# Last graph attention in one stage with its edges: masked counts, and factors of sources summed by PE

## The chip, the cores and the metric

One core of a Trainium2 chip runs the whole network as one program. The metric is the device time of one execution in microseconds (us). Engines are TensorE (PE, with PEld for its weight loads), VectorE (DVE), ScalarE (ACT), GpSimd (POOL) and SyncE (SP), which here only issues DMAs. Each runs its own instructions in order; semaphores join them.

## What is computed

Four blocks of a convolution and a mixture of experts. The change lies in the last one, a graph attention over 1024 nodes and 262144 edges that gates four experts:

```python
h = (x_flat @ W_gat).reshape(M, HEADS, NUM_EXPERTS)          # 4 heads x 4
a_src, a_dst = (h * att_src).sum(-1), (h * att_dst).sum(-1)
e = leaky_relu(a_src[src] + a_dst[dst], negative_slope=0.2)
ee = exp(e - segment_max(e, dst)[dst])
alpha = ee / (segment_sum(ee, dst)[dst] + 1e-16)
agg = segment_sum(h[src] * alpha, dst) + b_gat
scores = layernorm(agg).reshape(M, HEADS, NUM_EXPERTS).mean(1)
out = sum over the 2 best experts of softmax(scores) * (gelu(x @ W1 + b1) @ W2 + b2)
```

## The kernel before

A node pair can have several edges, so the graph is held as `countT`, a matrix of counts: source on the partition (8 blocks of 128), target on the free axis (1024). `l3_stage` runs two blocks of code, one after the other, all engines joining between them.

`l3_edges` (L2127) normalizes the tokens (`norm_*`), multiplies them by `wg`, and builds the counts in 8 segments of 128 sources. For each segment DVE writes one-hot rows (`hot`, L2189 to L2194: one `hot_t`, then six `hot_s`), PE multiplies them in `segment(s)` (an `eye` matmul for each half, 12 fp16 matmuls, and for the last segment also 16 fp32 ones for `last_row`), and ACT copies the bank to `countT` (`take`, L2387). The banks of two segments alternate; `free` lets `hot(s)` start when PE is done with segment s-2. Between segments DVE runs `heads` (the heads' a_src and a_dst, after hot(1)), `widest` (after hot(2)) and `first_window` (after hot(3)), each answering a small PE product. PE and ACT put the first four expert products `up`/`gelu` behind segments 3 to 6 and the last four behind segment 7. POOL clips each segment of counts to a `link` of 0 or 1 (L2178, 14 passes). After the last segment a loop over windows of 304 in a_src (one turn here) finds a bound `top` of each target's largest score: ACT exp, 64 small PE products, ACT log, DVE.

`l3_attend` (L2442) sets up rows over targets: 8 transposes and 16 products with `pick16` (L2515) are copied by ACT to `plain` and by DVE to `slope`. PE then computes the experts' second layer: 8 bias products of one row (L2521) and 32 products of 64 columns (L2526), each of two instructions. The main loop has 32 units, one for each source block and head, of 128x1024 elements in a ring of 8 buffers: ACT `above` (a Relu, L2564), DVE `smaller` (L2612), ACT exp (L2568), DVE `weigh` (times the counts, L2618), PE two products with 32 columns of the head (L2537), which add up in two PSUM banks. `above` waits through `acc` until PE has done the unit that held its buffer. After the loop, copies, 8 transposes, and a serial tail of small DVE operations (from `rden`, L2643): normalization, the two best experts, their weighing, transposes, and two output DMAs.

Of the kernel before, what the change touches and what calls it, by code (L numbers as in the profile page):

```python
# [2123 lines left out]
ROUND, MOST_WINDOWS = float(1 << 23), 32768.0  # L2124


def l3_edges(nc, m, w, codes, countT, r):  # L2127
# [4 lines left out]
    with ExitStack() as ctx:  # L2132
        sb = lambda name, shape, dt=F32: ctx.enter_context(nc.sbuf_tensor("l3e_" + name, shape, dt))
# [9 lines left out]
        lift = sb("lift", [P, 1])
        below, inside, raised = sb("below", [P, NB, HEADS3]), sb("inside", [P, NB, HEADS3]), sb("raised", [P, NB, HEADS3])
        share = sb("share", [P, NB, HEADS3], BF16)
        none, summed, log = sb("none", [P, NB, HEADS3]), sb("summed", [P, NB, HEADS3]), sb("log", [P, NB, HEADS3])
        small = [P, NB, HEADS3]
        S = lambda name: m.sem("l3e_" + name)
        block = ctx.enter_context(nc.Block())
        loops = lambda s, h: eye[:, T - P - s * P + h * HALF:T - P - s * P + (h + 1) * HALF]  # L2150
        by_head = lambda x: x.unsqueeze(1).broadcast_to(small)
        up_bank = lambda q: 4 + q % 2 if q < 4 else q
        sums = m.PS[:, 0, 0:NB * HEADS3].rearrange("p (n h) -> p n h", n=NB)

        @block.sync
        def _(sp):
# [666 lines left out]
```

## Time and profile before

| | |
|---|---|
| device time, median of 3 | 746.05 us (742.27 to 746.83) |
| span of the profiled execution | 743.8 us |
| its last stage from the norm's start (565.7) to the end | 178 us |
| PE, DVE, ACT, POOL busy | 77%, 67%, 51%, 37% of the span |

Busy shares are over the whole program; what bounds a stretch is read from that stretch. A matmul's recorded end is modelled and lies behind the start of the next one, so the pace of a run of matmuls is its length over their number. An instruction of DVE may likewise be recorded until after the next has begun; its pace is the distance of the starts. PEclk is the granted TensorE clock, 1.00 being 2.4 GHz and 0.50 being 1.2 GHz.

### The profile page before, as it was taken

The numbers are of one execution on the slowest core, as the hardware profiler recorded it, in microseconds if no ns is written. First come the engines' busy times: TensorE is split into PE (matmuls) and PEld (weight loads), VectorE is DVE, ScalarE is ACT, GpSimd is POOL, SyncE is SP. The second block draws the span as 40 slices with busy tenths as digits, with TensorE's granted clock in tenths as the row PEclk, the third lists the DMA queues.
The fourth block names the chain that finished last, engine by engine and source line by source line (L and its number), as shares of the span: only waits on it lengthen the run. The fifth ranks groups of instructions, "written<-read, shape, count | busy, mean of one in ns | idle before, by whom it ended". The sixth has DMA issues, their size and how long they took to land. (4 is left out here: it accounts for less than half of the span.)

```text
span 743.8 us, 8292 instructions
## 1 busy us (share of the span) xinstructions
PE 575.0 (77%) x2465; PEld 346.0 (47%) x2465; DVE 501.3 (67%) x1240; ACT 379.0 (51%) x570; POOL 276.7 (37%) x218
## 2 busy tenths in 40 slices
PE   4665679999997579573997764899595997988881
PEld 1555557777775467252443433434344334731110
DVE  2782576777676573478864885754396984949986
ACT  3102657788885363171545862471131336759851
POOL 4999166788886200111003961500102671000000
PEclk9998689999999689877899786797597897579995
DMA  3442000000000330221100003000200000000000
GB/s 101 111 135 53 1 1 1 0 2 1 0 1 0 84 35 1 62 99 56 33 1 0 2 2 86 0 1 1 67 0 28 1 1 8 1 0 0 0 0 15
DMA packets 18516, 18.44 MB, mean 25 GB/s; under 512 B 10954, under 2 KB 14347, under 8 KB 18088
## 3 DMA queue, kind: packets, MB, share of 16 engines
q1 hardware_dynamic: 18472, 17.93, 9.2%
q8 instruction: 19, 0.31, 0.2%
q14 instruction: 25, 0.20, 0.1%
HBM read 17.02 MB, written 0.26 MB: 23 GB/s over the span
## 5 line engine op out<-in xcount | busy, mean ns | idle before, releaser
L646 POOL TENSOR_TENSOR l0f_hid_lo<-l0f_hid,l0f_hid_hi 114x512 fp32r<-114x512 f32 (+1 forms) x75 | 98.0, 1316 | 48.4 <-ACT l0f_hid_hi L728 47.6
L824 DVE TENSOR_TENSOR l0f_hid<-l0f_silu,PS 114x512 f32<-114x512 f32 x96 | 65.6, 686 | 41.6 <-ACT l0f_silu L745 40.5
L682 PE MATMUL PS<-l0f_xs,l0w_hi 128*114 128x512 f32 x192 | 78.4, 408 | 0.0
L682 PE MATMUL PS<-l0f_xs,l0w_lo 128*114 128x512 f32 x192 | 77.3, 403 | 0.0
L745 ACT ACTIVATE l0f_silu<-PS 114x512 f32<-114x512 f32 x96 | 57.7, 602 | 31.6 <-PE PS L682 30.7
L2537 PE MATMUL PS<-l3f_ring,l3f_slots 128*32 128x512 f32 x128 | 54.9, 648 | 13.0 <-DVE l3f_ring L2618 13.0
L728 ACT CAST l0f_hid_hi<-l0f_hid 114x512 fp32r<-114x512 f32 x96 | 59.1, 616 | 2.9 <-DVE l0f_hid L824 2.3
L1331 POOL TENSOR_TENSOR l2c_den<-l2c_far,l2c_den 128x1024 f32<-128x1024 f32 x16 | 37.3, 2364 | 51.6 <-ACT l2c_den L1489 51.6
L2618 DVE SCALAR_TENSOR_TENSOR l3f_ring<-l3f_ring,l_countT 128x1024 f32<-128x1024 f32 x32 | 39.0, 1225 | 10.5 <-ACT l3f_ring L2568 10.5
L2564 ACT ACTIVATE l3f_ring<-l3r_plain,l3r_neg 128x1024 f32<-128x1024 f32 x32 | 36.0, 1134 | 12.0 <-PE PS L2537 11.9
L2612 DVE SCALAR_TENSOR_TENSOR l3f_ring<-l3f_slope,l3r_low,l3f_ring 128x1024 f32<-128x1024 f32 x32 | 40.9, 1284 | 0.4 <-ACT l3f_ring L2564 0.4
L682 PEld LDWEIGHTS PS<-l0f_xs,l0w_hi 128*114 128x114 f32 x192 | 34.8, 181 | 12.3 <-issue 2.6
L682 PEld LDWEIGHTS PS<-l0f_xs,l0w_lo 128*114 128x114 f32 x192 | 35.0, 182 | 10.5
L697 PE MATMUL PS<-l0f_hid_lo,l0w_w2p 114*128 114x512 f32 x96 | 38.2, 398 | 0.9 <-DVE l0f_hid_lo L829 0.5
L697 PE MATMUL PS<-l0f_hid_hi,l0w_w2p 114*128 114x512 f32 x96 | 38.4, 400 | 0.0
L2568 ACT ACTIVATE l3f_ring<-l3f_ring 128x1024 f32<-128x1024 f32 x32 | 33.6, 1049 | 7.6 <-DVE l3f_ring L2612 7.6
L174 PE MATMUL PS<-ident,Xn 128*64 128x128 f32 x48 | 11.5, 420 | 33.4 <-DVE Xn L111 33.4
L2537 PEld LDWEIGHTS PS<-l3f_ring,l3f_slots 128*32 128x32 f32 x128 | 10.8, 116 | 56.3 <-issue 28.7
L1340 PE MATMUL PS<-l2c_xp,l2c_wqkv 128*128 128x512 f32 x72 | 33.4, 617 | 0.8 <-ACT l2c_xp L129 0.8
L2178 POOL TENSOR_SCALAR l3e_link<-l_countT 128x512 bf16<-128x512 f32 x14 | 27.0, 1949 | 14.7 <-ACT l_countT L2387 14.6
L923 PE MATMUL PS<-l1c_vrow,l1c_pos_w 112*128 112x256 f32 x112 | 27.7, 410 | 4.5 <-DMA l1c_vrow<-l1c_vimg 4.5
L923 PEld LDWEIGHTS PS<-l1c_vrow,l1c_pos_w 112*128 112x128 f32 x112 | 22.7, 204 | 10.0 <-issue 5.7
(576 smaller groups left out, 1301.7 us busy)
## 6 DMA issues: line engine op xcount, KB each, us to landing
l0w_raw<-in_l_w SPq DMA_DIRECT2D x32, 170.5 KB, 3.1
l3k_edge<-in_edges SPq DMA_DIRECT2D x2, 1024.0 KB
l2c_wqkv<-in_l_wqkv SPq DMA_DIRECT2D x3, 384.0 KB, 4.7
l0w_w<-in_l_w SPq DMA_DIRECT2D x8, 142.5 KB
l2f_raw<-in_l_w SPq DMA_DIRECT2D x2, 512.0 KB, 5.6
l1c_pos_w<-in_l_pos_w SPq DMA_DIRECT2D x1, 784.0 KB, 5.1
l1c_vrow<-l1c_vimg SPq DMA_DIRECT2D x7, 88.0 KB, 3.6
l1f_raw<-in_l_w SPq DMA_DIRECT2D x2, 256.0 KB
```

The costliest lines, as they stand in the source:

```text
L646: g.tensor_tensor(hid_lo[0:k, q % HIDS, :], hid[0:k, q % HIDS, :], hid_hi[0:k, q % HIDS, :], ALU.subtract).then_inc(S("low_pool"), 1)
L682: last = t.matmul(m.PS[0:k, (one, two)[z], :], half[:, e, z, a:a + k], xs[:, h * HALF:(h + 1) * HALF], start=(half is ew.hi), stop=(half i ...
L697: last = t.matmul(m.PS[:, h, :], ew.w2p[0:k, e, j, :], x[0:k, q % HIDS, :], start=(j == 0 and x is hid_hi), stop=(j == NJ - 1 and x is hid ...
L728: a.copy(hid_hi[0:k, q % HIDS, :], hid[0:k, q % HIDS, :]).then_inc(S("hid_hi"), 1)
L745: a.activation(silu[0:k, q % RING0, :], m.PS[0:k, banks(r)[0], :], ACT.Silu).then_inc(S("silu"), 1)
L824: v.tensor_tensor(hid[0:k, at % HIDS, :], silu[0:k, at % RING0, :], m.PS[0:k, two, :], ALU.mult).then_inc(S("free"), 1)
L923: last = t.matmul(m.PS[:, 4 + c, (b % 2) * N:(b % 2 + 1) * N], pos_w[:, dx, g, :], vrow[:, b, :, dx:dx + WW], start=(dx == 0), stop=(dx == ...
L1331: g_.tensor_tensor(den[:, u % R], heads(far, u), den[:, u % R], ALU.subtract).then_inc(S("exponent"), 1)
L2537: last = t.matmul(m.PS[rows, f, :], slots[:, u // HEADS3, head(u), :], buffer(u)[:, f * HALF:(f + 1) * HALF], start=False, stop=True, skip ...
L2564: a.activation(buffer(u), plain[:, head(u), :], ACT.Relu, bias=neg[:, block_of(i, u), head(u)]).then_inc(S("above"), 1)
L2612: v.scalar_tensor_tensor(out=buffer(u), in0=slope[:, head(u), :], scalar=low[:, block_of(i, u), head(u)], in1=buffer(u), op0=ALU.add, op1= ...
L2618: v.scalar_tensor_tensor(out=buffer(u), in0=buffer(u), scalar=1.0, in1=counts_of(i, u), op0=ALU.min, op1=ALU.mult).then_inc(S("weighed"), 1)
```

## The change

`l3_edges` and `l3_attend` become one block, `l3_graph`. The window loop, `link`, `top`, `plain`, `slope`, Relu, `smaller`, the big exp and `weigh` are gone. A target's score depends on a source only through exp(a_src) or exp(0.2 a_src), by the sign of a_src + a_dst. So DVE makes one pass for each block and head: the count where a_dst > -a_src, else 0 (`rows` holds -a_dst along the targets). PE multiplies the masked counts by `V`: h and 1, times exponential factors of the source, in three pieces of 112 of its range and one for the slope branch. `Vc` times the unmasked counts gives the slope branch's total, from which the masked part is taken off. A chain of 14 DVE steps and one small exp weighs five sums for each target and head. A group of pieces spans 336; a loop over groups takes as many as the range of a_src needs.

The order changes too. `heads`, `widest` and the range follow hot(0), hot(1) and hot(2). PE takes two `up` before segment 0 and two after each of segments 0 to 2, the transposes for `rows` after 0, the products for `rows` (two fp32 instructions each, 4 rows) after 3 and 4, and the experts' second layer (`down`, as L2521 and L2526) after 5, 6 and 7. ACT's exp of the factors follows `take(7)`; POOL then writes V and Vc. From `rden` on the tail is as before.

```diff
-UPS_AT = {s: (s - 3,) for s in range(3, 7)}
-LATE_UPS = range(4, 8)
-SHRINK, WINDOW, LIFT, SLACK = 0.25, 304.0, 36.0, 1.0
+SPAN, SPANS, LIFT = 112.0, 3, 40.0
+PIECES = SPANS + 1
+REACH = SPAN * SPANS
...
+            for dst, src in ((w1, "l3_fw1"), (b1, "l3_fb1")):
                 sp.dma_start(dst[:], w[src]).then_inc(S("up_w"), 16)
+            sp.dma_start(pick4[:], w["pick4"]).then_inc(S("picks"), 16)
+            for dst, src in ((w2[:], w["l3_fw2"]), (b2[:], w["l3_fb2"].unsqueeze(0))):
+                sp.dma_start(dst, src).then_inc(S("down_w"), 16)
...
-            for s in range(SEGS - 1):
-                for h in range(2):
-                    half = slice(h * HALF, (h + 1) * HALF)
-                    g.wait_ge(S("count"), 2 * s + h + 1)
-                    g.tensor_scalar(link[:, s, half], countT[:, s, half], 1.0, None, ALU.min).then_inc(S("link"), 1)
...
+                for p in range(PIECES):
+                    step.go_on(g.tensor_scalar(under[:, :, p], flat(below), tops[:, p:p + 1], None, ALU.is_le))
+                step.go_on(g.tensor_tensor(factor[:], wide(flat(below)), by_piece(upper[:]), ALU.subtract))
...
+                g.wait_ge(S("exp"), i + 1)
+                step.go_on(g.tensor_tensor(factor[:], factor[:], inside[:], ALU.mult))
+                settled(i, 9)
+                step.go_on(g.tensor_tensor(V[:, :, :, 0:PIECES * (E3 + 1)].rearrange("p n h (w e) -> p (n h) w e", w=PIECES),
+                                           hf[:].rearrange("p n h e -> p (n h) e").unsqueeze(2).broadcast_to(pieces + [E3 + 1]),
+                                           factor[:].unsqueeze(3).broadcast_to(pieces + [E3 + 1]), ALU.mult))
+                settled(i, 10)
...
+                g.wait_ge(S("cleared"), i + 1)
+                step.go_on(g.tensor_tensor(shift[:, :, 0:PIECES], wide(flat(far)), by_piece(upper[:]), ALU.add))
+                settled(i, 12)
...
+            between = {0: heads, 1: widest, 2: range_of}
...
-            W = v.value_load(windows[0:1, 0:1], min_val=1, max_val=int(MOST_WINDOWS))
-            for h in range(2):
-                half = slice(h * HALF, (h + 1) * HALF)
-                v.wait_ge(S("count"), 2 * (SEGS - 1) + h + 1)
-                v.tensor_scalar(link[:, SEGS - 1, half], countT[:, SEGS - 1, half], 1.0, None, ALU.min).then_inc(S("last_link"), 1)
-            step = Chain(S("window"))
-            with v.Fori(0, W) as i:
-                step.base = 7 * i
-                v.wait_ge(S("raised"), i + 1)
-                v.tensor_tensor(share[:], raised[:], inside[:], ALU.mult).then_inc(S("share"), 1)
-                v.wait_ge(S("linked"), i + 1)
-                step.go_on(v.tensor_scalar(none[:], sums, 0.0, -BIG, ALU.is_equal, ALU.mult))
...
+            G = v.value_load(groups[0:1, 0:1], min_val=1, max_val=int(MOST_GROUPS))
+            v.wait_ge(S("row_copied"), 2 * HEADS3)
...
+            with v.Fori(0, G) as i:
+                step.base = 14 * i
+                v.sem_inc(S("cleared"), 1)
+                for b in range(NB):
+                    v.wait_ge(S("count"), 2 * (b + 1))
+                    v.wait_ge(S("acc"), NB * i + (b + 1))
+                    for h in range(HEADS3):
+                        v.scalar_tensor_tensor(out=buffer(b, h), in0=rows[:, h, :], scalar=ad[:, b, h:h + 1], in1=countT[:, b, :],
+                                               op0=ALU.is_lt, op1=ALU.mult).then_inc(S("masked"), 1)
+                v.wait_ge(S("acc"), NB * i + (NB + 2))
+                v.tensor_copy(aggT[:, HALF:T], m.PS[:, 1, :]).then_inc(S("aggT1"), 1)
+                v.wait_ge(S("allC"), i + 1)
+                v.wait_ge(S("factors"), 16 * i + 14)
+                v.wait_ge(S("turned"), i + 1)
+                step.go_on(v.tensor_copy(den[:, :, 0:SPANS], sums[:, :, E3:SPANS * (E3 + 1):E3 + 1]))
+                step(v, v.tensor_tensor(rest[:, :, 0, :], allC[:], sums[:, :, SPANS * (E3 + 1):PIECES * (E3 + 1)], ALU.subtract))
+                step(v, v.tensor_copy(den[:, :, SPANS:], rest[:, :, :, E3]))
...
+                step(v, v.tensor_scalar(peak80[:], peak[:], 80.0, None, ALU.add))
+                step(v, v.tensor_tensor(score5[:], shift[:], over(peak80[:], five), ALU.min))
+                v.tensor_tensor(score5[:], score5[:], over(peak[:], five), ALU.subtract).then_inc(S("scored"), 1)
+                v.wait_ge(S("weights"), i + 1)
+                step.go_on(v.tensor_tensor(weighed[:, :, 0:SPANS, :], sums[:, :, 0:SPANS * (E3 + 1)].rearrange("p m (w e) -> p m w e", w=SPANS),
+                                           score5[:, :, 0:SPANS].unsqueeze(3).broadcast_to([P, NB * HEADS3, SPANS, E3 + 1]), ALU.mult))
+                step.go_on(v.tensor_copy(shift[:, :, PIECES:], peak[:].unsqueeze(2)))
+                step(v, v.tensor_tensor(weighed[:, :, SPANS:, :], rest[:],
+                                        score5[:, :, SPANS:].unsqueeze(3).broadcast_to([P, NB * HEADS3, 2, E3 + 1]), ALU.mult))
+                v.tensor_reduce(rest[:, :, 1, :], weighed[:].rearrange("p m w e -> p m e w"), AX.X, ALU.add).then_inc(S("merged"), 1)
+                v.wait_ge(S("merged"), i + 1)
...
+            def turn_lead():
+                t.wait_ge(S("negd"), 1)
+                for j in range(NB):
+                    last = t.transpose(m.PS[0:HEADS3, 6 + j // 4, (j % 4) * P:(j % 4 + 1) * P], negd[:, j, :], m.ident[:])
...
+                t.matmul(m.PS[:, wide_bank(q), :], pick4[:, h, :], adT[:, f * HALF:(f + 1) * HALF], start=True, stop=True).then_inc(S("row_wide"), 1)
 
...
+            def between(s):
+                if s == 0:
+                    turn_lead()
+                    up(2)
+                    up(3)
+                if s == 1:
+                    turn_ends()
+                    up(4)
+                    up(5)
+                if s == 2:
+                    widen()
+                    up(6)
+                    up(7)
+                if s == 3:
+                    for q in range(4):
+                        row(q)
+                if s == 4:
+                    for q in range(4, 8):
+                        row(q)
+                if s == 5:
+                    for j in range(2):
+                        down(j)
+                if s == 6:
+                    for j in range(2, 4):
+                        down(j)
+                if s == 7:
+                    for j in range(4, 8):
...
+            up(0)
+            up(1)
             for s in range(SEGS):
                 segment(s)
...
+            with t.Fori(0, G) as i:
+                t.wait_ge(S("cleared"), i + 1)
+                for k in range(3):
+                    t.matmul(m.PS[:, k, :], zero[:, 0:P], zero[:], start=True, stop=False, **flags)
+                t.wait_ge(S("factors"), 16 * i + 11)
+                for b in range(NB):
+                    for q in range(4):
+                        last = t.matmul(m.PS[QUAD * q:QUAD * (q + 1), 2, 0:2 * P], Vc[:, b, :], quarter(b, q),
+                                        start=False, stop=True, tile_position=(0, QUAD * q), **flags)
+                    if b == NB - 1:
+                        last.then_inc(S("all"), 1)
+                    t.wait_ge(S("masked"), RING3 // 2 * NB * i + HEADS3 * (b + 1))
+                    for f in range(2):
+                        for h in range(HEADS3):
+                            last = t.matmul(m.PS[QUAD * h:QUAD * (h + 1), f, :], V[:, b, h, :], buffer(b, h)[:, f * HALF:(f + 1) * HALF],
+                                            start=False, stop=True, tile_position=(0, QUAD * h), **flags)
+                    last.then_inc(S("acc"), 1)
+                t.wait_ge(S("aggC"), i + 1)
+                for j in range(2):
...
+            gelu(0)
+            gelu(1)
+            take(0)
+            lead()
+            gelu(2)
+            gelu(3)
+            take(1)
+            gelu(4)
+            gelu(5)
+            take(2)
+            gelu(6)
+            gelu(7)
+            take(3)
+            for q in range(4):
+                widened(q)
+            take(4)
+            for q in range(4, 8):
+                widened(q)
+            for s in range(5, SEGS):
                 take(s)
...
-            W = a.value_load(windows[0:1, 0:1], min_val=1, max_val=int(MOST_WINDOWS))
-            with a.Fori(0, W) as i:
-                a.wait_ge(S("below"), i + 1)
-                a.activation(raised[:], raised[:], ACT.Exp, bias=lift[:], scale=SHRINK).then_inc(S("raised"), 1)
-                a.wait_ge(S("summed"), i + 1)
-                a.activation(log[:], summed[:], ACT.Ln).then_inc(S("log"), 1)
-            for q in LATE_UPS:
...
+                a.wait_ge(S("raised"), i + 1)
+                a.activation(factor[:], factor[:], ACT.Exp, bias=lift[:]).then_inc(S("exp"), 1)
...
-            v.wait_ge(S("above"), RING3 * i + (u + 1))
-            v.scalar_tensor_tensor(out=buffer(u), in0=slope[:, head(u), :], scalar=low[:, block_of(i, u), head(u)], in1=buffer(u),
-                                   op0=ALU.add, op1=ALU.min).then_inc(S("smaller"), 1)
-
-        def weigh(i, u):
-
-            v.wait_ge(S("exp"), RING3 * i + (u + 1))
-            v.scalar_tensor_tensor(out=buffer(u), in0=buffer(u), scalar=1.0, in1=counts_of(i, u), op0=ALU.min, op1=ALU.mult).then_inc(S("weighed"), 1)
```

## Rows read from the trace of the kernel before

**Rows 1.** Busy time by stretch; stretch, its us, engines with instruction counts, PEclk, DMA

```profile
core 0: us, PE busy (x) PEld busy (x) DVE busy (x) ACT busy (x) POOL busy (x), PEclk, DMA share, GB/s
576.00:613.40 37.40, 34.78 (x140) 13.80 (x141) 32.78 (x72) 11.57 (x20) 26.99 (x14) 0.94 0.00 1
613.40:623.30 9.90, 5.37 (x72) 3.06 (x72) 2.65 (x12) 7.88 (x11) 0.00 (x0) 0.90 0.01 2
623.30:634.30 11.00, 9.95 (x26) 5.97 (x26) 7.05 (x16) 6.80 (x12) 1.90 (x11) 0.50 0.04 12
634.30:651.50 17.20, 16.64 (x61) 14.63 (x62) 16.24 (x16) 13.11 (x13) 0.00 (x0) 0.50 0.00 1
651.50:660.00 8.50, 8.50 (x40) 5.33 (x40) 0.00 (x0) 0.66 (x1) 0.00 (x0) 0.57 0.00 0
660.00:721.70 61.70, 48.74 (x106) 9.29 (x104) 60.23 (x57) 51.83 (x51) 0.00 (x0) 1.00 0.00 0
721.70:725.50 3.80, 3.08 (x14) 1.21 (x12) 0.73 (x3) 1.76 (x2) 0.00 (x0) 1.00 0.00 0
725.50:743.80 18.30, 2.13 (x8) 1.08 (x8) 12.37 (x43) 2.99 (x6) 0.00 (x0) 0.54 0.07 15
```

**Rows 2.** Waits between 634 and 722 us: total, times, longest

```profile
ACT l3f_ring L2564 <- PE PS L2537: 11.9, 1, 11.9
DVE l3f_ring L2618 <- ACT l3f_ring L2568: 10.5, 2, 10.0
```

**Rows 3.** Timeline of DVE in the loop: start, us, what

```profile
702.91 1.29 DVE L2612 SCALAR_TENSOR_TENSOR l3f_ring<-l3f_slope,l3r_low,l3f_ring 128x1024 f32<-128x1024 f32 x1
704.11 1.23 DVE L2618 SCALAR_TENSOR_TENSOR l3f_ring<-l3f_ring,l_countT 128x1024 f32<-128x1024 f32 x1
705.24 1.29 DVE L2612 SCALAR_TENSOR_TENSOR l3f_ring<-l3f_slope,l3r_low,l3f_ring 128x1024 f32<-128x1024 f32 x1
```

**Rows 4.** Timeline of PE, runs of matmuls from three stages

```profile
412.68 1.94 PE L1423 MATMUL PS<-l2c_att,l2c_vt 128*32 128x256 f32 x16
...
585.25 0.59 PE L2320 MATMUL PS<-l3e_eye 128*128 128x512 f16 x2
...
608.71 1.95 PE L2324 MATMUL PS<-ident,l3e_last_row 128*128 128x128 f32 x16
...
613.40 3.67 PE L2354 MATMUL PS<-XT,l3r_w 64*128 64x512 f32 x8
...
634.86 7.16 PE L2521 MATMUL PS<-l3f_b,l3f_one 1*128 1x256 f32 x16 [0.83 <-ACT l3r_plain L2558]
...
641.94 13.91 PE L2526 MATMUL PS<-l3f_w,l3r_hid 128*128 128x64 f32 x64
```

**Rows 5.** Timeline of DVE between segments

```profile
575.22 0.95 DVE L2191 TENSOR_TENSOR l3e_hot_t<-l3e_iota,l3e_place 128x768 f16<-128x768 f16 x1
...
576.09 2.46 DVE L2194 TENSOR_SCALAR l3e_hot_s<-l3e_iota,l3k_place 128x1024 f16<-128x1024 f16 x6
...
593.34 3.85 DVE L2194 TENSOR_SCALAR l3e_hot_s<-l3e_iota,l3k_place 128x1024 f16<-128x1024 f16 x6
```

**Rows 6.** Timeline of ACT: a segment's copies, a table load, a small exp

```profile
588.56 1.07 ACT L2387 COPY l_countT<-PS 128x512 f32<-128x512 f32 x2 [2.52 <-PEq L2333]
...
614.47 1.28 ACT L2402 ACT_TABLE_LOAD   x1
...
615.77 0.32 ACT L2402 ACTIVATE l3e_raised<-l3e_raised,l3e_lift 128x32 f32<-128x32 f32 x1
```

**Rows 7.** Groups of POOL, large and small

```profile
L1331 POOL TENSOR_TENSOR l2c_den<-l2c_far,l2c_den 128x1024 f32<-128x1024 f32 x16 | 37.3, 2364 | 51.6 <-ACT l2c_den L1489 51.6
...
L2495 POOL TENSOR_TENSOR l3f_beta<-l3f_beta,l3r_vecs 128x4 f32<-128x4 f32 x2 | 0.4, 201 | 0.2
```

**Rows 8.** Timeline of DVE in the tail

```profile
726.43 0.29 DVE L2647 TENSOR_TENSOR l3f_agg<-l3f_agg,l3r_vecs 128x128 f32<-128x128 f32 x1
...
736.12 1.41 DVE L2685 TENSOR_TENSOR l3f_ring<-PS,l3f_gate 128x256 f32<-128x256 f32 x4
```

More of the change, by code:

```diff
@@ L2143, in l3_edges @@
[L2143 to L2148, printed above, removed]
+        base, least, reach, groups = sb("base", [P, HEADS3]), sb("least", [P, HEADS3]), sb("reach", [P, HEADS3 + 1]), sb("groups", [P, 1], I32)
@@ L2235, in first_window @@
-                do(v.memset(r.top[:], -3 * BIG))
-                below_base(m.dve_step)
-            between = {1: heads, 2: widest, 3: first_window}
+                v.tensor_scalar(groups[:], reach[:, HEADS3:], MOST_GROUPS, None, ALU.min).then_inc(S("groups_set"), 1)
+            between = {0: heads, 1: widest, 2: range_of}
             def draw_few():
@@ new lines, in _ @@
+            mean8, var8, dev8, rdev8 = (m.stat[:, j, :] for j in range(4))
+            do(v.tensor_reduce(mean8, agg[:], AX.X, ALU.add))
+            do(v.tensor_scalar(mean8, mean8, 1.0 / HF3, None, ALU.mult))
+            do(v.tensor_tensor(agg[:], agg[:], over(mean8, full), ALU.subtract))
+            do(v.tensor_tensor(sq[:], agg[:], agg[:], ALU.mult))
+            do(v.tensor_reduce(var8, sq[:], AX.X, ALU.add))
+            v.tensor_scalar(var8, var8, 1.0 / HF3, 1e-5, ALU.mult, ALU.add).then_inc(S("var"), 1)
@@ new lines, in down @@
+            def down(j):
+                k = j // 4
+                if j == 0:
+                    t.wait_ge(S("down_w"), 32)
+                    t.wait_ge(S("one"), 1)
+                    t.wait_ge(S("row_copied"), 2 * HEADS3)
+                if j % 4 == 0:
+                    t.wait_ge(S("gelu"), 4 + 4 * k)
+                if j % 2 == 0:
+                    for n in range(2):
+                        t.matmul(m.PS[:, 6 - 2 * k + (j % 4) // 2, n * E3 * C:(n + 1) * E3 * C], one[:], b2[:].rearrange("o e c -> o (e c)"),
+                                 start=(n == 0), stop=False, **flags)
+                for e in range(E3):
+                    q = UPS.index((k, e))
+                    last = t.matmul(expert(k)[:, j % 4, e, :], hid[:, q, (j % 4) * P:(j % 4 + 1) * P], w2[:, e, :], start=False,
+                                    stop=(j % 2 == 1 and e == E3 - 1), **flags)
+                if j % 4 == 3:
+                    last.then_inc(S("experts"), 1)
@@ L2369, in _ @@
-            t.wait_ge(S("last_link"), 2)
-            with t.Fori(0, W) as i:
-                t.wait_ge(S("share"), i + 1)
-                for j in range(NB):
-                    for k in range(NB):
-                        last = t.matmul(m.PS[:, 0, j * HEADS3:(j + 1) * HEADS3], link[:, k, j * P:(j + 1) * P], share[:, k, :],
-                                        start=(k == 0), stop=(k == NB - 1))
-                last.then_inc(S("linked"), 1)
+                between(s)
+            t.wait_ge(S("groups_set"), 1)
@@ L2378, in _ @@
+            for k in range(2):
+                t.wait_ge(S("result"), k + 1)
+                for j in range(4 * k, 4 * k + 4):
+                    last = t.transpose(m.PS[0:C, k, (j % 4) * P:(j % 4 + 1) * P], m.X[:, j, :], m.ident[:])
+                last.then_inc(S("out_turned"), 1)
         @block.scalar
```

549 lines of the change are left out of this document (233 added, 316 removed).

## The prediction

> **What bounds the kernel now.** The change touches the last stage alone, so I read that stage. First the busy times by stretch [rows 1]. The segments run from 576.0 to 613.4 with PE and DVE both nearly full. Then come 9.9 us of the window loop and late experts, 11.0 us of setting up rows, and the main loop from 634.3 to 721.7: 87.4 us. DVE is full in it except from 651.5 to 660.0, where it does nothing. The rest is a join of 3.8 us and a serial tail of 18.3 us.
>
> The waits tell why DVE stood still: ACT's `above` waited 11.9 us for PE, and DVE's `weigh` 10.0 us for ACT behind it [rows 2]. PE was at the experts' second layer (7.16 and 13.91 us, at PEclk 0.50), with the loop's products queued behind [rows 1, 4]. So two things bound the loop: 64 DVE passes, and PE's experts at half clock.
>
> The pace of a pass is read from starts: 1.20 us from a `smaller`, whose scalar is read per partition, to the next start; 1.13 from a `weigh` [rows 3].
>
> **What goes.** Half of the passes: 32 remain. With them go the Relu, the big exp, the 11.0 us of `plain` and `slope`, and the window loop with its log. The mask has a scalar per partition and two SBUF inputs, so I take 1.20 us for it; bounds 1.13 and 1.29, the pace of `weigh` and the full record of `smaller` [rows 3].
>
> **What moves: the segments get longer.** Prices: a segment is 3.3 us (585.25 to 588.56) plus 0.3 to the next order [rows 4, 6]; an `up` 0.92 (3.67 for four), a product for `rows` the same, being two fp32 instructions of 512 columns [rows 4]. Two `down(j)` with their bias products: at half clock 1.8 + 3.5. At full clock the bias halves to 0.9, and a product is held by its weight load, 0.12 an instruction as for `last_row` (1.95 for 16), so 2.0 [rows 4]. I take 2.9 us for two, bounded above by 5.3. DVE's hot is 3.3 (0.87 + 2.46) where POOL does not disturb it; the one under POOL's `link` passes took 3.85 for 2.46 [rows 5], and those passes go.
>
> Then, on the same clock as the trace:
> - Up 0 and 1 run at half clock, 3.4 to 3.7 us, before segment 0. PEclk 0.94 over the segments means some 4.5 us at half [rows 1]; about as much falls on segment 0 now. It ends at 584.8 (before: 581.5).
> - Transposes and two ups, 2.8: segment 1 ends at 590.9. DVE has waited since 582.2, for `widest` stands ahead of hot(2) and needs PE's turn behind segment 1. Hot(2) is written from 592.4 to 595.8; PE meanwhile does two ups.
> - Segment 2 ends at 596.5. `range_of` likewise holds hot(3) to 598.7: segment 3 ends at 602.8.
> - Four products for `rows`, 3.9 with waits for ACT's copies: segment 4 ends at 610.0. Four more: segment 5 at 617.1. DVE no longer bounds, PE does; hot(7), which waits for segment 5, is done at 620.5.
> - Downs 2.9 + 0.3: segment 6 at 623.5. Again, and segment 7 with `last_row`: 631.9.
>
> That is 18.5 us later than the 613.4 of before [rows 1]. `take` of any segment hides nothing new. The weights of `up` are issued ahead of the picks now, those of `down` behind them, on an SP queue that was idle; PE wants them 10 and 40 us later.
>
> At nothing I cost: the gelus and the two copies of `rows`' transposes, 0.6 to 0.7 us each on ACT, which is busy 11.6 of 37.4 us there [rows 1] (without that cover 0.7 for each that PE waits for); the new POOL memsets, which end while POOL waits for the range at 598.6 (they stand behind `eye`, so segment 0 doesn't wait for them); POOL's first steps for the factors, some 4 us after 598.6, done 30 us before ACT's exp asks for them; and the unmasked products, counted with their blocks below.
>
> **From segment 7 to the second batch of masks.** After hot(7) DVE has nothing ahead of the loop, and begins to mask at 621.2. Blocks 0 and 1 fill the ring: 8 x 1.20, done at 631. Block 2 waits for `acc`, PE's products of block 0, and all 24 passes behind it on DVE with it. PE waits for V and Vc. So the chain is: `take(7)` 1.1 us, a table load 1.28, exp 0.35 [rows 6], and POOL, whose two-input pass goes by (2364 - 201)/1020 = 2.1 ns an element [rows 7]: 128 elements 0.5, 640 for V 1.55, 160 for Vc at most 0.5, with its waits 2.6. V could cost 0.7 (a ns each) or 3.2 (twice the row, for its short inner runs). V is there at 637.3. PE's last downs (631.9 + 0.3 + 5.8 = 638.0) end about then, so neither hides the other; then a register load, three zeroing products and block 0 (3.8 us together): block 2 starts at 641.8. This wait of 11 us is where part of the gain goes.
>
> **The loop.** A block's products are 8 x 2 instructions of 512 columns and 4 x 2 of 256, into four groups of 32 columns in turn. One after the other that is 16 x 0.43 + 8 x 0.21 = 8.6 us at full clock, more than DVE's 4.8 a block. But the attention values of an earlier stage have the same form, 32 columns, four groups in turn: 16 instructions of 256 columns took 1.94 us, where one after the other they need 3.4 even at full clock [rows 4]. So four run abreast: 2.15 us a block at full clock, 4.3 at half. Both hide under DVE. The loop is 24 x 1.20 = 28.9: to 670.7.
>
> **The end.** From the last pass to `rden` before: 3.8 us [rows 1]; that holds the last products and copies, and I add 0.4 for turning the slope's total: 674.9. The combining chain: ten steps of 32 to 160 elements at 0.2 to 0.36 each (0.29 at 128 elements [rows 8]) make 2.9, the exp with its two crossings 0.45, products of 480 and 320 and the reduction of 800 elements at 1.04 ns each more (256 elements: 1.41 for four, overlapping [rows 8]) 2.4, loop ends 0.7: 6.4 to 6.8, so `rden` at 681.7. The tail's 18.3 us [rows 1] stay: its table loads lie beside DVE as before. Span 700.0.
>
> The sum replaces 743.8, that execution's span, and falls by 43.8. The median of the runs shown, 746.05, lies 2.3 above the span: **702 us**.
>
> **A rule that speaks against it.** Under POOL's passes six `hot_s` took 3.85 us instead of 2.46 [rows 5]; here POOL writes `shift` while DVE masks block 2. The Trainium skill, GPSIMD Engine Reference, section Specifications, says that POOL shares its SBUF interfaces with DVE and contends with DVE instructions that have two SBUF inputs, which a mask has. By that rule the mask slows by half for about 3 us: 703.5 instead of 702.
>
> **Rivals.**
> - *The clock falls in the new gaps.* At 623 to 651 PE was busy with matmuls of 16 rows, of one row, and of 64 columns, and stayed at 0.50 [rows 1]. The products for `rows` have 4 rows, the downs are those same products. If the clock falls at the first of them and stays down to the loop: rows 3.7 x 2 more, four segments 2.4 each, `last_row` 2, downs 2 x 2.4 before segment 7 and 4.5 after: 28 us, 730. For it: the same shapes did not raise the clock. Against: it has to fall first, whole segments lie between, and in the loop before it stayed at 1.00 [rows 1]. One or two spells are likelier: 706 to 718. Whole: 0.05; in part: 0.25.
> - *The column groups take turns (the other side).* With x us a block on PE, the end is 702 + 8x - 33: it begins to cost above 4.2 and passes the time before at x = 9.7. At full clock x = 8.6: 738. Where such a loop stays at half clock, 17.1: 806, slower. Against: the four abreast [rows 4]. 0.03.
> - *A second group.* If a_src spans over 333 in a head, loop and chain run twice: 32 x 1.20 + 4.2 + 6.8 = +49, 751. The window loop of 304 ran one turn (its exp stands once [rows 6], and PE, with 72 instructions in that stretch, did its 64 products once [rows 1]), so the span is below. 0.01.
> - *The segments don't grow that much.* If PE's added orders fit where I counted waits, or the clock rises during the first ups, 684 to 692. 0.11.
> - The forecast, 692 to 706: 0.55.
>
> **Numbers.** Predicted 702. The range 690 to 720 takes the forecast, most of the clock's partial falls, and the bounds of the mask (24 x 0.07 less or 0.09 more: -1.7, +2.2), V (-0.9, +1.7) and the downs; about 0.17 is left outside. A measurement of this kernel tells about 1% from no change. Faster by over 1% (below 738.6): 0.95, for only the turns at full clock, a long spell at half with a slow V, and the second group miss it. Within 1%: 0.03. Slower: 0.02.
>
> **What would show it.** 32 masks at a pace of 1.20 us; the loop's DVE idle only ahead of block 2, ended by PE, some 11 us; segment 7's copies at 631.9, with hot(2) and hot(3) late behind `widest` and `range_of`; in the loop a block's 24 matmuls within 2.2 us and PE idle more than half; the combining chain under 7 us; the tail 18.3. It is wrong if PEclk is 0.50 from the `rows` products on, if DVE waits for PE at blocks 3 to 7, or if POOL's V takes more than 4 us.

## The result

The changed kernel takes 710.98 us (median of four, 707.43 to 717.96) against 745.04 us (742.27 to 746.83): a ratio of 0.9561, 95% interval 0.9504 to 0.9618, faster by 4.4%. The forecast was 702 us, 690 to 720. The profiled execution spans 709.8 us where the sum gave 700.0.

The busy times of the changed kernel by stretch, columns as in [rows 1]:

```profile
576.00:607.40 31.40, 29.61 (x94) 11.07 (x94) 18.62 (x51) 12.48 (x21) 6.71 (x8) 0.88 0.00 1
607.40:622.90 15.50, 15.05 (x37) 5.06 (x36) 5.27 (x12) 4.02 (x8) 1.04 (x3) 0.67 0.00 0
622.90:637.40 14.50, 13.88 (x84) 9.41 (x84) 12.27 (x15) 2.12 (x4) 0.00 (x0) 1.00 0.01 3
637.40:650.80 13.40, 13.31 (x71) 8.09 (x75) 0.72 (x1) 2.76 (x4) 3.64 (x8) 0.66 0.01 1
650.80:679.60 28.80, 17.86 (x152) 4.79 (x144) 28.79 (x24) 0.37 (x1) 0.00 (x0) 0.86 0.00 1
679.60:685.00 5.40, 4.89 (x26) 1.65 (x26) 0.69 (x2) 0.78 (x2) 0.00 (x0) 0.71 0.00 0
685.00:691.70 6.70, 0.00 (x0) 0.00 (x0) 5.75 (x16) 1.62 (x2) 0.00 (x0) 0.84 0.00 0
691.70:709.80 18.10, 2.12 (x8) 1.07 (x8) 12.37 (x43) 2.88 (x5) 0.00 (x0) 0.50 0.06 14
```

The loop of 87.4 us in [rows 1] has become 51.1 us, from the first mask at 628.46 to 679.6: two blocks of masks in 9.7 us beside segments 6 and 7, a wait of 12.7, and 28.8 us in which DVE is full and PE busy for 17.9. Ahead of it stand two stretches in which PE is full and its clock is not: 0.67 from 607.4 to 622.9, and 0.66 from 637.4 to 650.8, means of 0.50 (1.2 GHz) for the larger part and 1.00 (2.4 GHz). PE alone in shorter stretches (stretch, its us, busy time and count, PEclk, DMA) shows that the first of them holds two spells at half clock, one in segment 4 and one from within the second `rows` set to within segment 5, with full clock between:

```profile
607.70:611.00 3.30, 3.30 (x10) 0.50 0.00 0
611.10:614.40 3.30, 3.00 (x11) 1.00 0.00 0
614.50:621.30 6.80, 6.80 (x13) 0.50 0.00 0
621.40:641.70 20.30, 19.44 (x117) 1.00 0.01 2
```

DVE's waits from 570 to 700 us, as in [rows 2]:

```profile
DVE l3g_ring L2394 <- PE PS L2610: 12.7, 1, 12.7
DVE l3g_hot_t L2298 <- PEq L2504: 10.4, 2, 7.2
DVE l3g_end L2322 <- PE PS L2516: 10.1, 1, 10.1
```

The largest is the one forecast ahead of block 2 (11 us). PE's timeline, columns as in [rows 4]: the products for `rows` (L2529) with the one-hot products of segments 4 to 6 (L2498), the last downs (L2553), block 0 and two blocks inside the loop (L2610):

```profile
603.67 3.75 PE L2529 MATMUL PS<-l3g_adT,l3g_pick 4*128 4x512 f32 x8 [0.45 <-PE PS L2498]
...
607.92 4.32 PE L2498 MATMUL PS<-l3g_hot_s,l3g_hot_t 128*128 128x512 f16 x12
612.53 5.40 PE L2529 MATMUL PS<-l3g_adT,l3g_pick 4*128 4x512 f32 x8 [0.30 <-PE PS L2498]
...
618.69 4.06 PE L2498 MATMUL PS<-l3g_hot_s,l3g_hot_t 128*128 128x512 f16 x12
...
626.60 2.75 PE L2498 MATMUL PS<-l3g_hot_s,l3g_hot_t 128*128 128x512 f16 x12
...
641.50 3.43 PE L2553 MATMUL PS<-l3g_w,l3g_hid 128*128 128x64 f32 x16
...
647.10 3.64 PE L2610 MATMUL PS<-l3g_ring,l3g_V 128*32 128x512 f32 x16
...
655.74 1.92 PE L2610 MATMUL PS<-l3g_ring,l3g_V 128*32 128x512 f32 x16 [1.71 <-DVE l3g_ring L2394]
...
665.31 3.32 PE L2610 MATMUL PS<-l3g_ring,l3g_V 128*32 128x512 f32 x16 [2.43 <-DVE l3g_ring L2394]
```

The same twelve products take 4.32 and 4.06 us behind 4-row products (segments 4 and 5) and 2.75 in segments 1, 2, 6 and 7. The second set for `rows` takes 5.40 us against 3.75 for the first. The clock also falls inside the loop, where all products have 128 rows: the block at 665.31 takes 3.32 us instead of 1.92, hidden under DVE.

### The profile page after: what moved, and what is told of

Same layout as the page of the kernel before. It is cut to its first block and busy times, and to the rows that moved or that the text cites. A ratio compares the mean times of both kernels' runs of the same rounds, so it can differ in the third digit from the quotient of the medians.

```text
span 709.8 us, 8032 instructions
## 1 busy us (share of the span) xinstructions
PE 541.5 (76%) x2468; PEld 331.6 (47%) x2468; DVE 452.3 (64%) x1184; ACT 309.5 (44%) x504; POOL 262.5 (37%) x234
## 5 line engine op out<-in xcount | busy, mean ns | idle before, releaser
L2394 DVE SCALAR_TENSOR_TENSOR l3g_ring<-l3g_rows,l3g_ad,l_countT 128x1024 f32<-128x1024 f32 x32 | 38.4, 1277 | 14.8 <-PE PS L2610 12.7
L682 PEld LDWEIGHTS PS<-l0f_xs,l0w_hi 128*114 128x114 f32 x192 | 34.8, 181 | 12.3 <-issue 2.6
L2610 PE MATMUL PS<-l3g_ring,l3g_V 128*32 128x512 f32 x128 | 21.1, 789 | 11.0 <-DVE l3g_ring L2394 11.0
L2498 PE MATMUL PS<-l3g_hot_s,l3g_hot_t 128*128 128x512 f16 x96 | 26.5, 434 | 0.3 <-DVE l3g_hot_s L2301 0.3
L174 PEld LDWEIGHTS PS<-ident,Xn 128*64 128x64 f32 x48 | 7.5, 168 | 37.9 <-DVE Xn L111 36.6
L829 DVE TENSOR_TENSOR l0f_hid_lo<-l0f_hid,l0f_hid_hi 114x512 fp32r<-114x512 f32 x21 | 24.8, 1180 | 0.0
L588 POOL TENSOR_TENSOR l0w_lo<-l0w_raw,l0w_hi 128x1364 fp32r<-128x1364 f32 x8 | 24.5, 3063 | 0.6
L1572 DVE TENSOR_TENSOR l2c_att<-l2c_wgt,PS 128x1024 f32<-128x1024 f32 x16 | 19.2, 1219 | 6.6 <-ACT l2c_wgt L1495 4.3
```

Source lines behind the costliest of these rows:

```text
L682: last = t.matmul(m.PS[0:k, (one, two)[z], :], half[:, e, z, a:a + k], xs[:, h * HALF:(h + 1) * HALF], start=(half is ew.hi), stop=(half i ...
L2394: v.scalar_tensor_tensor(out=buffer(b, h), in0=rows[:, h, :], scalar=ad[:, b, h:h + 1], in1=countT[:, b, :], op0=ALU.is_lt, op1=ALU.mult). ...
L2498: last = t.matmul(seg_bank(s, h), hot_t[:, s % 2, j, :], hot_s[:, s % 2, j, h * HALF:(h + 1) * HALF], start=False, stop=(j == SLOT - 1), * ...
L2610: last = t.matmul(m.PS[QUAD * h:QUAD * (h + 1), f, :], V[:, b, h, :], buffer(b, h)[:, f * HALF:(f + 1) * HALF], start=False, stop=True, ti ...
```

## The experiments

The hypothesis after the result: 5 of the missing 9 us go to the clock behind the 4-row products, and what else stands between segment 5 and the loop is PE's order (last downs, block 0). The rival: ACT's copies, or PE's waits for them, cost the time. Start times of this stage differ by up to 8.5 us between profiles (segment 0's copies at 580.5 to 588.9), more than most edits move. So beside the times the table gives, from each profile, the distance from segment 0's copies to the end. The runs e, f and h were taken on three chips, each beside the kernel before (745.76, 745.07 and 744.34 us). The intervals of the ratios hold the spread of the kernel before as well: those of e1 and e2 overlap, though their runs do not (708.06 to 717.46 and 702.62 to 706.95).

| kernel | median us | ratio to before (95%) | segment 0's copies to the end |
|---|---|---|---|
| changed, in the first profile | 710.98 | 0.9561 (0.9504 to 0.9618) | 124.7 |
| e1: the same again | 710.93 | 0.9536 (0.9492 to 0.9579) | 130.1 |
| e2: `rows` from 128 rows | 704.68 | 0.9464 (0.9419 to 0.9509) | 118.7 |
| e3: masks made twice | 738.96 | 0.9919 (0.9887 to 0.9952) | 154.0 |
| e4: ring of 12 | 705.46 | 0.9488 (0.9446 to 0.9530) | 119.7 |
| f1: e2, downs in the loop | 700.42 | 0.9424 (0.9380 to 0.9469) | 113.2 |
| f2: e2, exp early | 704.88 | 0.9464 (0.9419 to 0.9510) | 120.3 |
| f3: e2, both | 695.00 | 0.9345 (0.9305 to 0.9385) | 110.1 |
| f4: e2, products by head | 705.37 | 0.9477 (0.9415 to 0.9539) | 120.0 |
| h1: f3, bias from 128 rows | 692.56 | 0.9311 (0.9272 to 0.9349) | 106.8 |
| h2: h1, downs spread | 694.29 | 0.9322 (0.9280 to 0.9364) | 105.4 |
| h3: h2, ring of 12 | 693.48 | 0.9340 (0.9294 to 0.9387) | 105.5 |

**The same again, and products for `rows` from 128 rows.**

> The changed kernel once more, unedited, beside the kernel before: the yardstick for the other three on the same chip. Expected 711 us, between 706 and 717 (the changed kernel's executions so far lay from 707.4 to 718.0), and the same places of a lower granted clock as in its profile: 0.66 to 0.69 from the first products for `rows` to the end of segment 5, 0.50 to 0.54 at the last downs and at the loop's first block.

> The eight products for `rows` get 128 rows instead of 4: `pick4` and `adT` are padded with zeros, the result is the same, and the count, columns and order of the matmuls stay. Theory A (the clock falls at products of few rows): the granted clock stays at 1.00 from segment 4 through segment 5; segment 4 takes 3.3 us instead of 5.0, the second four products 3.7 instead of 5.4, segment 5 3.3 instead of 5.0; segment 7's copies begin some 5 us earlier and the time falls by 5 us, by up to 8 if the last downs keep the clock too. Rival B (the clock falls for the gaps in which PE waits for ACT's copies of `rows`, or for something else in that stretch, whatever the number of rows): the clock there stays at 0.66 to 0.69 and the time does not move by more than 2 us.

```diff
-        pick4 = sb("pick4", [HEADS3, HEADS3, P])
+        pick4 = sb("pick4", [P, HEADS3, P])
-        adT, rows = sb("adT", [HEADS3, T]), sb("rows", [P, HEADS3, T])
+        adT, rows = sb("adT", [P, T]), sb("rows", [P, HEADS3, T])
+            g.memset(adT[:], 0.0).then_inc(S("adT0"), 1)
```

The repeat gave 710.93 us (708.06 to 717.46). In its profile (span 715.6) the two spells are there again, and two more follow them, from 625.6 to 632.4 over segment 6 and from 635.9 to 639.2 over `last_row`:

```profile
628.34 4.77 PE L2498 MATMUL PS<-l3g_hot_s,l3g_hot_t 128*128 128x512 f16 x12
...
637.23 2.91 PE L2493 MATMUL PS<-ident,l3g_last_row 128*128 128x128 f32 x16
```

How many spells there are thus differs between executions of one kernel. From segment 0's copies to segment 7's it is 52.4 us in the first profile and 57.4 in this one, 5.0 of the 5.4 us by which the two differ in the table; that spells also make the other executions spread over 10 us is likely, but no profile of them is there to show it. With 128 rows the spells are gone; stretch and timeline of PE:

```profile
606.50:617.00 10.50, 10.02 (x37) 3.92 (x35) 5.42 (x12) 4.05 (x8) 1.52 (x4) 1.00 0.00 0
...
606.99 2.75 PE L2499 MATMUL PS<-l3g_hot_s,l3g_hot_t 128*128 128x512 f16 x12
610.05 3.76 PE L2530 MATMUL PS<-l3g_adT,l3g_pick 128*128 128x512 f32 x8 [0.30 <-PE PS L2499]
...
614.07 2.75 PE L2499 MATMUL PS<-l3g_hot_s,l3g_hot_t 128*128 128x512 f16 x12
```

Columns, count and order are the same, and so are, in the first set, the gaps ahead of ACT's copies (0.27 to 0.38 us in both). The granted clock is 1.00, and the median falls by 6.3 us (expected 5). Rival B falls: the number of rows was the cause of the spells in segments 4 and 5. All four profiles with products of 4 rows have them (the first, e1, e3, e4), none of the eight with 128 rows has one there. The last downs and block 0 stay at half clock (0.54 from 634.5 to 645.6). The executions now lie within 4.3 us (702.62 to 706.95) instead of 9.4.

**Does DVE set the loop's pace?**

> Each of the 24 masks of blocks 2 to 7 is made twice by DVE, the first time into memory that is no longer used; PE's work and order stay. Theory (DVE's passes set the pace of the loop): + 24 x 1.20 = 28.8 us, the loop 57.6 us instead of 28.8. Rival (PE's 16 products and 8 quarters of a block, or ACT, set it): the second passes are hidden in part, less than + 15 us.

```diff
+                        if b >= 2:
+                            v.scalar_tensor_tensor(out=spare(b, h), in0=rows[:, h, :], scalar=ad[:, b, h:h + 1], in1=countT[:, b, :],
+                                                   op0=ALU.is_lt, op1=ALU.mult)
```

28.0 us more (738.96 against 710.93), expected 28.8. Nothing of a second pass hides. The pace is 1.20 us from start to start, as in [rows 3]:

```profile
649.58 1.28 DVE L2398 SCALAR_TENSOR_TENSOR l3k_code<-l3g_rows,l3g_ad,l_countT 128x1024 f32<-128x1024 f32 x1 [12.59 <-PE PS L2616]
650.78 1.28 DVE L2400 SCALAR_TENSOR_TENSOR l3g_ring<-l3g_rows,l3g_ad,l_countT 128x1024 f32<-128x1024 f32 x1
```

This is also the gain seen from the other side: with 56 passes instead of 32, 6.8 of the 34.8 us to the kernel before are left.

The run also bears on the clock. Its blocks 2 to 7 come 9.6 us apart instead of 4.8, PE waits 5 to 6.5 us ahead of each, and all of them take 3.5 to 3.6 us, though every product in the loop has 128 rows:

```profile
659.29 3.64 PE L2616 MATMUL PS<-l3g_ring,l3g_V 128*32 128x512 f32 x16 [6.47 <-DVE l3g_ring L2400]
...
668.85 3.64 PE L2616 MATMUL PS<-l3g_ring,l3g_V 128*32 128x512 f32 x16 [5.07 <-DVE l3g_ring L2400]
```

So products of few rows are one thing that stood ahead of half clock here, and PE's waits another.

**Is the wait ahead of the loop one for a buffer?**

> The ring gets 12 buffers instead of 8 (the four more lie in memory that is no longer used), so block 2 too is masked before PE's first block is done. Theory (DVE's 12.7 us wait ahead of the loop is a wait for a free buffer, ended by PE's block 0): block 2's four passes go into the wait, 4.8 us of it are gone and the time falls by 4.8 us. Rival (the end is set by PE, which has the first three blocks to do at half clock before it keeps up): DVE waits as long at a later block, the time falls by less than 2 us.

```diff
-        buffer = lambda b, h: ring[:, (b % 2) * HEADS3 + h, :]
+        third = lambda h: (codes.code, codes.key)[h // 2][:, (h % 2) * T:(h % 2 + 1) * T]
+        buffer = lambda b, h: third(h) if b % 3 == 2 else ring[:, (b % 3) * HEADS3 + h, :]
```

5.5 us less than e1, expected 4.8. DVE's wait fell from 12.7 us in the first profile to 7.7, and none came up later. The segments are as long in both (52.4 us from segment 0's copies to segment 7's); e1's profile, with its two more spells, has the wait at 18.2 us and is left out of this comparison:

```profile
DVE l3g_ring L2395 <- PE PS L2611: 7.7, 1, 7.7
```

**What stands between segment 5 and the loop.**

> On the kernel with the 128-row products (704.7 us, span 703.1 in profile): the experts' second layer leaves the segments and goes into the main loop, two `down` behind the products of each of blocks 1 to 4. Theory A (between segment 5 and the loop PE's order sets the end): segments 6 and 7 begin 3.2 us earlier each and nothing stands between segment 7 and the zeroing products but `take(7)`; segment 7's copies come at 625.4 instead of 631.6, the exp ends at 628.2, V is there at 630.4, block 0 is done at 633 to 635 and block 2 is masked from 634 instead of 645.6: DVE's wait falls from 13.3 to 2 us and the time by 11. The loop takes the downs (2.0 to 2.9 us for two) where PE was idle for 2.4 us in each block. Rival B (no room in the loop: PE needs 2.5 us a block and 2.9 for two downs, over DVE's 4.8, and the clock falls at the downs' products of one row): DVE waits for PE at blocks 3 to 6, and half of the 11 us or more is given back.

> On the kernel with the 128-row products: only ACT's exp of the factors is moved, from behind `take(7)` to behind `take(5)` (for one group of pieces, as here), so that POOL writes V 12 us earlier, at about 622 instead of 635. Theory A (PE's last downs and V end at about the same time, and PE's are the later: 639.9 against some 635): the time stays within 2 us. Rival B (V is what block 0 waits for): the time falls by 4 us or more.

> On the kernel with the 128-row products: both edits, the downs in the loop and the exp behind `take(5)`. Theory A: V is there at 622, segment 7 ends at 625, block 0 is done at 630 to 632, when DVE, which masks from 622.6, has done blocks 0 and 1 (632.3): its wait for a buffer is gone, the 32 passes run through in 38.5 us, and the time falls by 13 us, to 691. Rival B, as for the downs alone: DVE waits inside the loop instead. Since POOL's steps for `shift` now run beside masks, the pace of those masks shows whether POOL slows them: 1.20 us if not, 1.6 or more if as six `hot_s` under POOL's passes in the kernel before.

```diff
+DOWNS_AT = {1: (0, 1), 2: (2, 3), 3: (4, 5), 4: (6, 7)}
...
-                if s == 5:
-                    for j in range(2):
-                        down(j)
...
+                    for j in DOWNS_AT.get(b, ()):
+                        down(j)
...
             for s in range(5, SEGS):
                 take(s)
+                if s == 5:
+                    a.wait_ge(S("lift"), 1)
+                    a.wait_ge(S("raised"), 1)
+                    a.activation(factor[:], factor[:], ACT.Exp, bias=lift[:]).then_inc(S("exp"), 1)
```

The exp alone moves nothing (704.88 against 704.68): PE's last downs end later than V anyway. Its profile has a spell over segment 6, which took 3.45 us instead of 2.75, and 48.8 us between segment 0's copies and segment 7's instead of 47.2; this is the 1.6 us by which its last column is above e2's. The downs alone give 4.3 us instead of 11. Two things kept the rest. V is now what PE waits for (5.06 us at block 0), and POOL's steps for it run beside DVE's masks, where they are slow:

```profile
627.67 1.01 POOL L2271 TENSOR_TENSOR l3g_factor<-l3g_factor,l3g_inside 128x128 f32<-128x128 f32 x1 [20.11 <-ACT l3g_factor L2672]
628.85 2.04 POOL L2273 TENSOR_TENSOR l3g_V<-l3g_hf,l3g_factor 128x640 f32<-128x640 f32 x1 [0.18 <-POOL l3g_factor L2271]
631.08 1.08 POOL L2277 COPY l3g_Vc<-l3g_V 128x160 f32<-128x160 f32 x1 [0.18 <-POOL l3g_V L2273]
```

In the changed kernel, where DVE stood still, V took 1.28 us and Vc 0.32:

```profile
640.96 1.28 POOL L2271 TENSOR_TENSOR l3g_V<-l3g_hf,l3g_factor 128x640 f32<-128x640 f32 x1 [0.18 <-POOL l3g_factor L2269]
642.42 0.32 POOL L2275 COPY l3g_Vc<-l3g_V 128x160 f32<-128x160 f32 x1 [0.18 <-POOL l3g_V L2271]
```

The eight masks beside them took 10.94 us instead of 9.66, one of them 2.30 (groups of DVE in f1: least, median and longest ns, first and last start):

```profile
L2396 DVE SCALAR_TENSOR_TENSOR l3g_ring<-l3g_rows,l3g_ad,l_countT x8: 1275/1280/2301, 622.3 to 631.9; 128x1024 f32<-128x1024 f32 x8
```

The second thing is half clock for blocks 0, 3 and 7 (3.64, 3.17 and 2.78 us). Both edits together give 9.7 us, expected 13. V is then written before the masks begin, and 20 masks run in 24.09 us, a pace of 1.20, with the steps for `shift` beside them. Then DVE does wait for PE, at blocks 5 to 7 (1.63, 2.09 and 0.39 us), since PE falls to half clock behind the downs:

```profile
619.80 24.09 DVE L2396 SCALAR_TENSOR_TENSOR l3g_ring<-l3g_rows,l3g_ad,l_countT 128x1024 f32<-128x1024 f32 x20 [2.32 <-issue]
645.52 4.87 DVE L2396 SCALAR_TENSOR_TENSOR l3g_ring<-l3g_rows,l3g_ad,l_countT 128x1024 f32<-128x1024 f32 x4 [1.63 <-PE PS L2603]
...
635.03 3.45 PE L2603 MATMUL PS<-l3g_ring,l3g_V 128*32 128x512 f32 x16
638.41 1.12 PE L2551 MATMUL PS<-l3g_b,l3g_one 1*128 1x256 f32 x4
639.47 2.00 PE L2555 MATMUL PS<-l3g_w,l3g_hid 128*128 128x64 f32 x16
```

So Rival B had a part: 4.1 us of waits, where 3.3 of the 13 us are missing.

**The products of one row too.**

> On the kernel with 128-row products for `rows`, the downs in the loop and the exp behind `take(5)` (695.0 us; in its loop DVE waits 4.1 us for PE, which falls back to half clock behind three of the four pairs of downs: blocks of 3.2 to 3.5 us instead of 1.9): the other products of one row, the bias of the second layer and the zeroing ones, get 128 rows too, padded with zeros. Theory A (products of few rows are what brings the clock down): all blocks behind the downs take 1.9 us, PE needs 2.5 + 3.05 a block against DVE's 4.8 on four blocks, 3 us in all, which the ring's one spare block hides; DVE's waits in the loop fall from 4.1 us to under 1, the time by 3 to 4, to 691 or 692. Rival B (the downs' 64-column products or the waits between blocks bring it down): the blocks stay at 3.2 to 3.5 us and the time at 695.

> As the kernel with 128-row bias and zeroing products, and the eight downs spread over blocks 0 to 6, one behind each, two behind block 2. Theory A (PE's room in the loop is 2.3 us a block, a pair of downs takes 3.05, one down 1 to 2): DVE doesn't wait in the loop at all, 0 to 1 us less than with pairs, 691. Rival B (the clock falls in any case): blocks at 3.2 us and one down need 1.1 + 3.2 + 1.5 = 5.8 us against 4.8, a us more at each of seven blocks less the spare block, 694.

> As the kernel with the downs spread, with the ring of 12 buffers. Theory A (no wait for a buffer is left that the longer ring could fill): no change, within 1 us of the one before. Rival B (the loop still waits for PE at some blocks): 1 to 4 us less.

```diff
-sb("b2", [1, E3, C])
+sb("b2", [P, E3, C])
-        one, zero = sb("one", [1, P]), sb("zero", [1, HALF], F16)
+        one, zero = sb("one", [P, P]), sb("zero", [P, HALF], F16)
```

With the bias and zeroing products from 128 rows all blocks of h1 behind the downs take 1.90 us, and DVE makes its 32 masks without a stop:

```profile
637.40 1.90 PE L2603 MATMUL PS<-l3g_ring,l3g_V 128*32 128x512 f32 x16
639.23 1.13 PE L2551 MATMUL PS<-l3g_b,l3g_one 128*128 128x256 f32 x4
640.20 1.89 PE L2555 MATMUL PS<-l3g_w,l3g_hid 128*128 128x64 f32 x16
...
622.51 38.44 DVE L2396 SCALAR_TENSOR_TENSOR l3g_ring<-l3g_rows,l3g_ad,l_countT 128x1024 f32<-128x1024 f32 x32 [2.13 <-issue]
```

From segment 0's copies to the end it is 3.3 us less than f3, but that is one profile of each, and two profiles of the changed kernel lay 5.4 apart. The median is 2.4 less (692.56) where 3 to 4 were expected, and the two intervals overlap: that the time fell is likely, not shown.

What the rows did to the clock is plainest at block 0, which in f3 and h1 alike has only the zeroing products and its own eight with `Vc` ahead of it, behind a wait of 1.53 us:

```profile
623.80 0.81 PE L2592 MATMUL PS<-l3g_zero 1*128 1x512 f16 x3 [1.53 <-ACT l_countT L2630]
...
625.39 3.14 PE L2603 MATMUL PS<-l3g_ring,l3g_V 128*32 128x512 f32 x16
```

```profile
626.69 0.82 PE L2592 MATMUL PS<-l3g_zero 128*128 128x512 f16 x3 [1.53 <-ACT l_countT L2630]
...
627.90 1.90 PE L2603 MATMUL PS<-l3g_ring,l3g_V 128*32 128x512 f32 x16
```

The first pair is f3, the second h1. With 128 rows block 0 took 1.90 us in h2 and h3 too. So one profile stands against three; in the other eight with zeroing products of one row block 0 took 2.86 to 3.64 us, but there the last downs, or in f1 a wait of 5 us, stand ahead as well.

For the bias products it is less clear: behind a pair of downs three of four blocks were at half clock in f3 but only one of four in f1, with the same products of one row; none of four in h1; and one block each in h2 (3.53 us) and h3 (3.62), where no product of few rows is left in the loop. A few spells at half clock thus remain, and what brings them is not shown.

Spreading the downs and the longer ring change nothing that the medians tell. h2 came out at 694.29, the number of its rival B, while its profile has no wait of DVE in the loop, as theory A had it; 1.7 us more than h1 cannot be told from nothing here. For the ring no change was expected, since no wait for a buffer is left. h1 has the lowest median, 0.9311 of the kernel before; f3 and the three behind it cannot be told apart.

**Why four column groups run abreast.**

> On the kernel with the 128-row products: only the order of a block's 16 instructions changes, both halves of a head behind each other, so that two products (four instructions) in a row go into the same group of 32 columns. Theory (four column groups run abreast because neighbours go to different groups): a full-clock block takes longer than 1.9 us, about 3.4 where two of a group take turns; all of it hides under DVE's 4.8 us a block, and only the first and the last block show, + 1 to 3 us in all. Rival (the order makes no difference, the queue finds the free group): 1.9 us a block, the time stays.

```diff
-                    for f in range(2):
-                        for h in range(HEADS3):
+                    for h in range(HEADS3):
+                        for f in range(2):
```

```profile
656.88 1.95 PE L2611 MATMUL PS<-l3g_ring,l3g_V 128*32 128x512 f32 x16 [2.40 <-DVE l3g_ring L2395]
```

1.95 us a block at full clock, and 705.37 us: the theory falls, the rival holds. Four instructions in a row for one group don't keep the next group waiting, so the order of the products is free here. That engines run their instructions in order, as said of the cores, thus does not hold for PE across column groups: with the program's order kept, and 0.43 us for each instruction of a group behind the other, the sixteen would need an estimated 13 x 0.43 = 5.6 us. What lets PE do so stays open.

## Why the prediction was right and where it was not

The direction, the range and the mechanism held; the forecast was 9 us low. Its sum against the trace, in its order:

- *Segments.* From segment 0's copies (584.8 forecast, 585.07) to those of segment 3 all four came within 0.7 us: hot(2) stood behind `widest` (written from 592.52, forecast 592.4) and hot(3) behind `range_of` (599.05, forecast 598.7). From segment 4 on the step failed: 612.36, 622.88, 629.48 and 637.47 where 610.0, 617.1, 623.5 and 631.9 stood. The term mis-sized is the second `rows` set and segments 4 and 5: 5.40, 4.32 and 4.06 us (the segments' twelve products) at a granted clock of 0.67, priced as at 1.00; with 128 rows they took 3.76, 2.75 and 2.75. This is the first rival in its partial form (0.25, 706 to 718), which is the outcome: for the 4 rows of the products, as e2 shows, and not for the gaps. I weighed against it that the clock has to fall first and that whole segments lie between the 4-row products. The trace shows that it fell behind the first set (0.50 from 607.7), that segment 4 did see it rise (1.00 from 611.1), and that it fell again in the second set (0.50 from 614.5 to 621.3): a whole segment between did not keep the second spell away. With 128 rows segment 0's copies and segment 7's lie 47.2 us apart, where the sum had 47.1: the rest of the step was right.
- *Downs.* Two in the segments took 1.10 + 2.00 us, 2.9 forecast. The last two went at half clock, 1.12 + 3.43; with the 5.6 us from above PE's end came at 644.9, not 638.0.
- *V.* POOL needed 0.45 + 1.28 + 0.32 with its waits, 2.4 us, forecast 2.6; it was done 2 us ahead of PE, and moving it alone moved nothing (f2).
- *Zero and block 0.* 3.8 us forecast, 5.9 measured (1.46 of zeroing, then block 0 in 3.64 at half clock). Block 2 began at 650.81, 9.0 us late. DVE's wait, 12.7, is close to the 11 forecast only since the masks, behind hot(7), began 7.3 us late as well (628.46 against 621.2).
- *Loop.* 24 passes in 28.9 us forecast, 28.79 measured. A block's 24 matmuls were put at 2.15 us; at full clock they keep that pace (f1: 661.63 to 663.78 from one block to the next). But PE was to be idle for more than half of the loop and was for 38% (17.86 us busy of 28.8), since some of its blocks ran at half clock. That PE is never what DVE waits for inside the loop held even so.
- *Join and combining.* 11.0 us forecast, 12.1 measured: the last block and its turn at a clock of 0.71, and the reduction of 800 elements 1.53 us, of the 2.4 that stood for it and two products together. Tail 18.1, forecast 18.3.

The 9.8 us of the span are thus 5.6 at `rows` and segments 4 and 5, 1.3 at the last downs, 2.1 at zeroing and block 0, 1.1 behind the loop, less 0.3: most of it half clock. The other rivals are out: the groups ran abreast, one group of pieces sufficed (32 masks), and the segments did grow. The median lies 1.2 above the span, 2.3 was taken.

The rule on POOL: in the changed kernel the `shift` steps ran from 642.70 to 644.7, in DVE's wait, so nothing was slowed and its 1.5 us were not paid. Where V was made beside masks (f1), one mask took 2.30 us instead of 1.28 and POOL's steps lost 2 us. The Trainium skill, SBUF — State Buffer, section "SBUF: two separate sides", says that the shared pair is held by whichever engine starts first, for its whole instruction; f1 agrees: one mask was late by 1.0 us and one by 0.2, not all of them by half, and POOL's steps by 0.6 to 1.0. f3 agrees on POOL's side alone: its five `shift` steps took 4.8 us instead of 1.7, but the 20 masks, which by that sentence should have waited in their turn, lost 0.1.

## What to carry to other kernels

When a product of few rows stands among wide ones, look at the granted clock behind it: here eight instructions of 4 rows, 3.75 us long, brought half clock to the segments behind them. Padding them with zeros to 128 rows left their own duration as it was and gave 6.3 us. Padding the products of one row left theirs as well, went with a block 0 at full clock in three profiles of three, and gave 2.4 us that the intervals do not separate from nothing. Few rows are not the only thing to look for: in e3 blocks of 128 rows ran at half clock behind waits of 5 to 6.5 us. Before an engine is made faster, ask what it will wait for at the start of the loop: 12.7 us of the gain stood in one wait, and it took the downs' place, the exp's place and the clock together to get it back. Compare distances inside the stage when start times differ between runs by more than the edit moves.

## What the runs showed of the hardware

- Matmuls into different groups of 32 output columns ran abreast whatever their order in the queue: 16 instructions of 512 columns in 1.92 us in turn, and in 1.95 us with four in a row for each group.
- With rows of zeros the clock stayed up: in segments 4 and 5 a granted clock of 0.67 with products of 4 rows, 1.00 with 128, of which 124 were zero.
- POOL's small steps took longer beside DVE's masks: the `shift` steps of 96 and 32 elements 1.22 and 1.01 us in f3, beside masks, against 0.47 and 0.35 in the changed kernel, with DVE idle. First f3, then the changed kernel:

```profile
620.27 1.22 POOL L2282 TENSOR_SCALAR l3g_shift<-l3g_shift 128x96 f32<-128x96 f32 x1 [0.20 <-POOL l3g_shift L2280]
621.57 1.01 POOL L2283 TENSOR_SCALAR l3g_shift<-l3g_shift 128x32 f32<-128x32 f32 x1
```

```profile
643.29 0.47 POOL L2280 TENSOR_SCALAR l3g_shift<-l3g_shift 128x96 f32<-128x96 f32 x1 [0.20 <-POOL l3g_shift L2278]
643.84 0.35 POOL L2281 TENSOR_SCALAR l3g_shift<-l3g_shift 128x32 f32<-128x32 f32 x1
```
